# A masked aggregation on one core: x in two 12-bit parts against word masks that ScalarE spreads, in place of three bf16 parts against fp8 masks

## The diff under test

- x is split into two parts instead of three: the upper 20 bits of the word (`x_top`, by VectorE, then copied to `x_hi` by GpSimd) and the exact rest (`x_lo`, by GpSimd). Both are float32r, and so are the masks: `maskT` holds one 32-bit word for each entry. A half takes 16 matmuls of 512 columns.
- VectorE converts every chunk from int32 to bytes (`min` then `mult`). There is no pairing: each chunk is transposed by itself.
- ScalarE reads the transposed bank as fp8 (e5m2) with a stride of four bytes and spreads it to float32r words, and sums the entries on the way (`accum_out`). These sums replace `seen` in the check.
- The bias enters through a 512-column bf16 matmul (`spread`) ahead of each projection instead of through `x_bias`, which is gone; VectorE adds x itself.
- `adj` has six places instead of eight, x four instead of five. The transposes stand two halves ahead of their products. The first chunks are no longer loaded and converted by half chunks.

```diff
-    NADJ = 8
-    NX = 5
+    NADJ = 6
+    NX = 4
...
-        maskT = sb("maskT", [P, NMT, J, O, P, WORD], fp8)
+        maskT = sb("maskT", [P, NMT, J, WORD, OP], fp32r)
+        x_top = sb("x_top", [P, TILES, D], u32)
+        x_hi = sb("x_hi", [P, 2, TILES, D], fp32r)
+        x_lo = sb("x_lo", [P, 2, TILES, D], fp32r)
...
+        def part_products(part, slot, places, bank, first, last_part):
+            n = (places.stop - places.start) * OP
             for t in range(TILES):
...
+                last = nc.tensor.matmul(h_ps[:, bank, 0:n], (x_hi, x_lo)[part][:, slot, t, :],
+                                        maskT[:, places, t // WORD, t % WORD, :],
+                                        start=(first and t == 0), stop=(last_part and t == TILES - 1))
+
+        def spread_bias(y, tiles):
+            n = tiles.stop - tiles.start
+            nc.tensor.matmul(y[:, 0:n, :], spread[:, :], bias_parts[:, 0:n, :], start=True, stop=False)
...
+            def expand(u):
+                act.wait_ge(turned, u + 1)
+                if u >= NMT:
+                    act.wait_ge(multiplied, u - NMT + 1)
+                nc.scalar.activation(maskT[:, u % NMT], turned_codes(u % NTP), ACT.Copy,
+                                     accum_out=counts[:, u:u + 1]).then_inc(expanded, 1)
...
+            for hf in range(HALVES - 1):
+                if hf >= 1:
+                    copy_half(hf - 1)
+                for u in (2 * hf + 3, 2 * hf + 4):
+                    if u < UNITS:
+                        expand(u)
+                if hf >= 2:
+                    finish_half(hf - 2)
...
+            def convert(u):
+                dve.wait_ge(adj_loaded[u % NADJ], 16 * (u // NADJ + 1))
+                if u >= NMASK:
+                    dve.wait_ge(turned, u - NMASK + 1)
+                nc.vector.tensor_scalar(mask[:, u % NMASK], adj_sb[:, u % NADJ].bitcast(u32), CAP, SET,
+                                        ALU.min, ALU.mult).then_inc(masked, 1)
...
+            for hf in range(HALVES - 1):
+                for u in (2 * hf + 5, 2 * hf + 6):
+                    if u < UNITS:
+                        convert(u)
+                if hf % 2 == 0 and hf // 2 + 1 < B:
+                    top(hf // 2 + 1)
+                if hf >= 1:
+                    add_half(hf - 1)
+                    measure_half(hf - 1)
+                if hf >= 2:
+                    finish_half(hf - 2)
...
+            for hf in range(HALVES - 1):
+                if 2 * hf + 4 < UNITS:
+                    turn(2 * hf + 4)
+                hi_products(hf)
+                if 2 * hf + 5 < UNITS:
+                    turn(2 * hf + 5)
...
+                if hf >= 1:
+                    project_half(hf - 1)
+                lo_products(hf)
```

More of the change, by code:

```diff
@@ L13 @@
 CH = 4
[L14 to L19, removed]
+SET = 60.0
+CAP = 2.0
+FULL = 2048.5
+TOP_BITS = 0xFFFFF000
 def relational_layer(nc, x, adj, weight, bias, out):
-    fp32, bf16, fp8 = mybir.dt.float32, mybir.dt.bfloat16, mybir.dt.float8e4
-    code = mybir.dt.float8e3
-    i32, u32 = mybir.dt.int32, mybir.dt.uint32
+    fp32, fp32r, bf16 = mybir.dt.float32, mybir.dt.float32r, mybir.dt.bfloat16
+    code = mybir.dt.float8e5
+    i32, u32, u8 = mybir.dt.int32, mybir.dt.uint32, mybir.dt.uint8
     ALU, ACT, AX = mybir.AluOpType, mybir.ActivationFunctionType, mybir.AxisListType
@@ L33, in relational_layer @@
     O = TILES // CH
+    OP = O * P
     HT = 2 * O
@@ L88, in relational_layer @@
         out_sb = sb("out_sb", [P, B, TILES, D], fp32)
-        h_all = out_sb[:, B - R:B]
-        seen = sb("seen", [P, BANK], u32)
         above = sb("above", [P, 2], fp32)
-        warm = sb("warm", [P, BANK], mybir.dt.float32r)
-        scratch = sb("scratch", [P, 1], fp32)
+        warm = sb("warm", [P, BANK], bf16)
+        scratch = sb("scratch", [P, R * CH + 2], fp32)
+        act_scratch = sb("act_scratch", [P, R * CH + 1], fp32)
         flag = sb("flag", [1, 1], i32)
+        h_all = adj_sb[:, CH:CH + 2].rearrange("d n w -> d (n w)").bitcast(fp32).rearrange(
+            "d (r t p) -> d r t p", r=R, t=TILES)
         h_ps = pb("h_ps", [P, NBANK, BANK], fp32)
@@ L100, in relational_layer @@
         weights_loaded = sem("weights_loaded")
+        bias_cleared = sem("bias_cleared")
         bias_loaded = sem("bias_loaded")
+        bias_split = sem("bias_split")
         const_set = sem("const_set")
+        warm_set = sem("warm_set")
+        scratch_set = sem("scratch_set")
         x_loaded = [sem(f"x_loaded{s}") for s in range(NX)]
[L104 to L108, removed]
         adj_loaded = [sem(f"adj_loaded{s}") for s in range(NADJ)]
         masked = sem("masked")
-        pair_made = sem("pair_made")
         turned = sem("turned")
[L113 to L117, removed]
+        expanded = sem("expanded")
+        topped = sem("topped")
+        hi_made = sem("hi_made")
+        lo_made = sem("lo_made")
         multiplied = sem("multiplied")
@@ L160, in upper @@
         def upper(values):
-            return values.bitcast(bf16).rearrange("p t (d two) -> p t two d", two=2)[:, :, 1, :]
+            return values.bitcast(bf16).rearrange("p (d two) -> p two d", two=2)[:, 1, :]
         def load_adj(eng, b, ch, slot, done):
@@ L170, in store, with take_top, take_lo, turn_words @@
             eng.dma_start(out_p[b][:, tiles.start * D:tiles.stop * D], flat(out_sb[:, place, tiles])).then_inc(done, 16)
[L172 to L186, removed]
+        def take_top(x_slot, done):
+            nc.vector.tensor_scalar(flat(x_top[:, :]), flat(x_sb[:, x_slot]).bitcast(u32), TOP_BITS, None,
+                                    ALU.bitwise_and).then_inc(done, 1)
+        def take_lo(eng, x_slot, slot, done):
+            eng.tensor_tensor(flat(x_lo[:, slot]), flat(x_sb[:, x_slot]), flat(x_top[:, :]).bitcast(fp32),
+                              ALU.subtract).then_inc(done, 1)
+        def turn_words(of, bank, done):
             words = of.bitcast(fp32).rearrange("p (o k j) -> p o j k", o=O, j=J)
             for j in range(J):
-                for o in tiles:
+                for o in range(O):
                     place = (j * O + o) * P
@@ L192, in turn_words, with turned_codes @@
             last.then_inc(done, 1)
[L194 to L208, removed]
+        def turned_codes(bank):
+            return tp_ps[:, bank].bitcast(code).rearrange("k (j q e) -> k j e q", j=J, e=WORD)
+        def part_products(part, slot, places, bank, first, last_part):
+            n = (places.stop - places.start) * OP
             for t in range(TILES):
[L210 to L213, removed]
-            return last
+                last = nc.tensor.matmul(h_ps[:, bank, 0:n], (x_hi, x_lo)[part][:, slot, t, :],
+                                        maskT[:, places, t // WORD, t % WORD, :],
+                                        start=(first and t == 0), stop=(last_part and t == TILES - 1))
+            return last
+        def spread_bias(y, tiles):
+            n = tiles.stop - tiles.start
+            nc.tensor.matmul(y[:, 0:n, :], spread[:, :], bias_parts[:, 0:n, :], start=True, stop=False)
         def project(h_of, y, relations, tiles, done, by):
@@ L218, in project @@
                 for r in range(relations):
-                    last = nc.tensor.matmul(y[:, n, :], h_of(r)[:, s], w_sb[:, r, :],
-                                            start=(r == 0), stop=(r == relations - 1))
+                    last = nc.tensor.matmul(y[:, n, :], h_of(r)[:, s], w_sb[:, r, :], start=False,
+                                            stop=(r == relations - 1 and s == tiles.stop - 1))
             last.then_inc(done, by)
@@ L273, in load_batch @@
                 if b >= NX:
-                    sp.wait_ge(multiplied, CH * (b - NX + 1))
-                    sp.wait_ge(biased, b - NX + 1)
+                    sp.wait_ge(added, CH * (b - NX + 1))
                 load_x(sp, b, b % NX, x_loaded[b % NX])
[L278 to L283, removed]
-            load_batch(0)
-            load_piece(1, 0)
-            load_piece(1, 1)
-            for u in range(PIECED, UNITS):
+            load_unit(0)
+            load_batch(0)
+            load_unit(1)
+            sp.wait_ge(bias_cleared, 1)
+            for q in PARTS:
+                sp.dma_start(bias_rows[q:q + 1, :], bias.unsqueeze(0)).then_inc(bias_loaded, 16)
+            sp.dma_start(w_sb[:, 0, :], weight[0]).then_inc(weights_loaded, 16)
+            for u in range(2, UNITS):
                 load_unit(u)
-                if u == CH:
-                    sp.dma_start(bias_sb[:, :], bias.unsqueeze(0).to_broadcast([P, D])).then_inc(bias_loaded, 16)
-                    sp.dma_start(w_sb[:, 0, :], weight[0]).then_inc(weights_loaded, 16)
+                if u % CH == 1 and u // CH + 1 < B:
+                    load_batch(u // CH + 1)
                 if u == 3:
                     load_batch(1)
-                if u > 1 and u % CH == 1 and u // CH + 1 < B:
```

(132 more changed lines are left out.)

269 lines of the change are left out of this document (68 added, 201 removed).

## The program it belongs to

```python
# x (8, 1024, 128) fp32; adj (8, 1024, 1024) int32; weight (4, 128, 128); bias (128,)
rel_ids = jnp.arange(1, R + 1)                        # R = 4
masks = (adj[None] == rel_ids[:, None, None, None]).astype(x.dtype)
h = jnp.einsum('rbnm,bmd->rbnd', masks, x)
y = jnp.einsum('rbnd,rdo->bno', h, weight) + bias
out = layernorm(x + y)                                # over the last axis, eps 1e-5, no affine
```

## The kernel as it stood

| | before |
|---|---|
| time, median of 3 | 136.88 us (136.84 to 136.92) |
| profiled execution: its own time | 135.64 us |
| profiled execution: span | 133.9 us |
| busy: PE / DVE / ACT / POOL | 119.4 / 100.2 / 78.4 / 71.5 us |
| 40 to 60 us: busy PE / DVE / ACT / POOL | 19.92 / 19.36 / 15.45 / 14.14 us |
| 40 to 60 us: moved by DMA | 419 GB/s |
| 97 to 110 us: moved by DMA | 117 GB/s |
| HBM read / written | 37.88 / 4.19 MB |
| granted clock of TensorE, 40 to 122 us | 1.00 |
| one half on VectorE behind the masks: add, 4 statistics, 4 aggregations, variance, 2 normalized tiles | 0.68, 0.87, 0.38, 0.18, 0.60 us |
| 128x512 copied from PSUM by ScalarE; its 2 normalized tiles of a half | 0.60; 0.86 us |

### Profiler output for the unedited kernel

One profiled execution on the slowest core, in us unless ns is written; L12 is line 12 of the kernel. 1 busy time (PEld: TensorE's weight loads), 2 busy tenths in 40 slices (PEclk: granted clock), 3 DMA queues, 4 the chain that ended last, 5 costly groups with the idle time before them and its releaser, 6 DMA issues.

```text
span 133.9 us, 2116 instructions
## 1 busy us (share of the span) xinstructions
PE 119.4 (89%) x675; PEld 73.2 (55%) x675; DVE 100.2 (75%) x274; ACT 78.4 (59%) x81; POOL 71.5 (53%) x79
## 2 busy tenths in 40 slices
PE   5884879949979999999999999999999999999920
PEld 4553668714526474746464646464656555567810
DVE  1487333177429999999999897969699999967871
ACT  3004862682699786959494949494949494123050
POOL 3000009950903995599379919990964559705260
PEclk9999999995999999999999999999999999999997
DMA  4999969999999999999999999999961200300322
GB/s 109 415 436 423 416 237 423 421 431 412 427 423 420 417 411 426 416 421 423 415 422 411 428 414 423 418 421 415 411 279 54 109 0 5 126 31 0 159 78 86
DMA packets 7788, 42.23 MB, mean 315 GB/s; under 512 B 864, under 2 KB 1376, under 8 KB 3936
## 3 DMA queue, kind: packets, MB, share of 16 engines
q1 hardware_dynamic: 7776, 42.08, 76.8%
HBM read 37.88 MB, written 4.19 MB: 314 GB/s over the span
## 4 chain that ended last, share of the span: by engine, by line
PE 63%; DMA 16%; ACT 5%; SPq 5%; DVE 5%; issue 2%; POOL 2%; POOLq 0%; DVEq 0%; ACTq 0%
PE h_ps L212 49%; DMA adj_sb<-in_adj_dram 16%; PE y_ps L219 9%; PE tp_ps L191 5%; ACT mask L183 4%; SPq L164 2%; POOL scale L237 2%; SPq L279 1%; DVE paired L492 1%; DVE stats L225 1%; SPq L167 1%; DVE total L509 1%; ACT h_sb L416 0%; DVE mean_var L230 0%; DVE out_sb L241 0%
## 5 line engine op out<-in xcount | busy, mean ns | idle before, releaser
L183 ACT ACTIVATE mask<-adj_sb 128x2048 fp8e3<-128x2048 int32 x30 | 55.9, 1902 | 14.3 <-DMA adj_sb<-in_adj_dram 14.3
L212 PE MATMUL h_ps<-maskT,x_sb 128*128 128x512 fp8e4 (+1 forms) x152 | 32.9, 359 | 3.5 <-DVE maskT L199 2.9
L212 PE MATMUL h_ps<-maskT,x_fine 128*128 128x512 fp8e4 (+1 forms) x152 | 32.0, 352 | 0.4 <-DVE x_fine L176 0.4
L212 PE MATMUL h_ps<-maskT,x_rest 128*128 128x512 fp8e4 (+1 forms) x152 | 32.2, 353 | 0.0
L179 POOL TENSOR_TENSOR x_bias<-x_sb,bias_sb 128x1024 f32<-128x1024 f32 x8 | 21.3, 2660 | 18.1 <-DMA bias_sb<-in_L_gnn_bias_dram 18.1
L199 DVE TENSOR_SCALAR maskT<-tp_ps 128x512 uint32<-128x512 uint32 x30 | 19.4, 683 | 11.4 <-PE tp_ps L191 11.4
L492 DVE SCALAR_TENSOR_TENSOR paired<-mask 128x512 uint32<-128x512 uint32 x13 | 20.3, 1562 | 6.6 <-ACT mask L183 6.1
L212 PEld LDWEIGHTS h_ps<-maskT,x_sb 128*128 128x128 bf16 x152 | 14.4, 97 | 19.0 <-DVE maskT L199 3.3
L356 POOL TENSOR_SCALAR minus_mean<-mean_var 128x4 f32<-128x4 f32 (+1 forms) x16 | 3.1, 195 | 37.2 <-DVE var_eps L234 21.4
L212 PEld LDWEIGHTS h_ps<-maskT,x_rest 128*128 128x128 bf16 x152 | 14.8, 98 | 11.5 <-DVE x_rest L173 0.3
L212 PEld LDWEIGHTS h_ps<-maskT,x_fine 128*128 128x128 bf16 x152 | 14.6, 96 | 11.8 <-DVE x_fine L176 0.7
(11 more groups left out here) (31 smaller groups left out, 63.8 us busy)
## 6 DMA issues: line engine op xcount, KB each, us to landing
adj_sb<-in_adj_dram SPq DMA_DIRECT2D x30, 1024.0 KB, 18.2
x_sb<-in_x_dram SPq DMA_DIRECT2D x8, 512.0 KB, 18.2
out_dram<-out_sb SPq DMA_DIRECT2D x7, 512.0 KB, 12.9
adj_sb<-in_adj_dram SPq DMA_DIRECT2D x4, 512.0 KB, 5.2
out_dram<-out_sb SPq DMA_DIRECT2D x1, 256.0 KB, 2.0
out_dram<-out_sb SPq DMA_DIRECT2D x2, 128.0 KB, 1.9
bias_sb<-in_L_gnn_bias_dram SPq DMA_DIRECT2D x1, 64.0 KB, 14.7
w_sb<-in_L_gnn_weight_dram SPq DMA_DIRECT2D x1, 64.0 KB, 14.5
```

What stands on the lines that cost most here:

```text
L183: nc.scalar.activation(mask[:, slot % NMASK].bitcast(code), adj_sb[:, slot % NADJ], ACT.Copy, scale=CODE, saturate=False).then_inc(done, 1)
L212: last = nc.tensor.matmul(h_ps[:, bank, 0:n], x_t, m_t, start=(part == 0 and t == 0), stop=(part == PARTS - 1 and t == TILES - 1))
```

## A guess before measuring

TensorE, the bound before, no longer leads alone; VectorE with waits for GpSimd sets about 6.1 us a half. Last conversion near 101 us, its transposes, 12 us of products and projections and an 8 us tail: span 122, time 125 (118.5 to 134).

## Timing with the edit

Run time went down by 5.5%.

| | before | after |
|---|---|---|
| time, median | 136.86 us (136.83 to 136.92) | 129.54 us |
| ratio, 95% interval | | 0.9451 (0.9421 to 0.9481) |
| profiled execution: its own time, span | 135.64, 133.9 us | 129.43, 127.7 us |
| busy: PE / DVE / ACT / POOL | 119.4 / 100.2 / 78.4 / 71.5 us | 104.4 / 90.5 / 85.1 / 79.4 us |
| one half in the steady stretch | 6.8 us (70.61 - 63.84, from TensorE's chain) | 6.2 us ((99.2 - 49.9) / 8, from VectorE's adds) |

One of the four executions of the changed kernel, at 181.09 us with a mean clock of 0.564, is left out of the ratio but stands in the median of 129.54 us; the other three took 129.0 to 129.65 us, with a median of 129.43.

The account below looks back on a forecast made before the run.

Parts of the forecast that it names:

- Float32r matmuls run as fast as bf16 ones: On TensorE, 512-column float32r matmuls were to take about the bf16 0.226 us each, giving a half of 5.7 us.
- VectorE's conversion to bytes keeps its fast rate: On VectorE, converting two chunks was to take about 1.25 us each, within 5.5 us of work a half.
- the slow rival: VectorE's two-operation conversion runs at half speed, 2.3 us a chunk: 8.2 us a half, about 152 us; slower overall had 0.11.
- ScalarE is just below the others: ScalarE's spreading, copy and normalizing were to take 5.3 us a half, more if the sum costs extra.
- A half takes 6.1 us, because GpSimd's large operations hold VectorE's fast ones up by 0.6: VectorE's 5.5 us of work a half plus 0.6 us waiting for GpSimd's large operations: about 6.1 us.
- The loads, 5.6 us a half, are near but not the limit: Loading two chunks and half a batch of x, 2.36 MB at 419 GB/s, was to take 5.6 us a half.
- Last chunk converted near 101 us, then its transposes and 12 us of products, to about 114: Near the end: last conversion near 101 us, then its transposes and 12 us of products and projections.
- A tail of 8 us: At the kernel's end, behind the last products and projections, 8 us more were expected until the span ends.
- Span 122, time 125: The whole kernel: profiled span 122 us and time 125 us, with a range of 118.5 to 134.

## Afterwards

### Why the prediction was right, and where it was off

The forecast was faster, 125 us within 118.5 to 134; measured were 129.54 us, a ratio of 0.9451 (0.9421 to 0.9481). The main cause of the gain is that the third bf16 part is gone: eight of 24 matmuls of 512 columns a half, 1.80 us of 6.8. Put back as a third float32r group in 15 halves it costs 21.9 us (151.45). That run is 14.6 us above the kernel before: so much the rest of the change costs with TensorE as the bound, which leaves the 7.3 us gained. Counted in TensorE's own rows, the third part was 27 us (15 halves of 1.80). About 10 of them are spent again on four more transposes and the bias in each half (0.47 + 0.22), and some 10 more on halves that now wait (6.2 us against the 5.8 of TensorE's work), on a longer end (11.0 us against 6.7) and on slightly slower products.

- *Float32r matmuls run as fast as bf16 ones*: right. Eight take 1.86 us against 1.80; a half adds up to 5.78 us of TensorE time, forecast was 5.7.
- *VectorE's conversion to bytes keeps its fast rate*: right, 1.27 us a chunk, forecast 1.25; the slow rival (2.3 us a chunk, 152 us) did not occur.
- *ScalarE is just below the others*: right. Spreading takes 1.88 us and the sum 0.20 more; without the sum the kernel takes the same 129.52 us.
- *A half takes 6.1 us, because GpSimd's large operations hold VectorE's fast ones up by 0.6*: the pace was right, 6.03 us over 13 halves and 6.2 in the steady stretch, but the reason only in small part, and so the agreement is in part luck. The larger piece is a ring of waits the forecast did not have: conversion, transposes, projection, add, statistics, normalizing, next conversion. With the projection moved ahead of the second transposes the kernel takes 127.18 us, 2.4 less. The contention is real: with GpSimd's split cut to 8 of 1024 columns it takes 128.05, and both together 124.97, 4.6 less. But alone it is 0.1 us a half (1.5 us in 15), not the 0.6 that the forecast put in. In the steady stretch it shows on short variance steps, of 0.17 us alone, which grow to 0.5 us in the changed kernel and to 1.49 with the projection first, and not on the conversions; only two conversions near the start were held (1.53 and 2.35 us against 1.23).
- *The loads, 5.6 us a half, are near but not the limit*: right. With half the bytes of adj the pace stays at 6.02 us a half and the time falls by 1.2 us, all at the start.
- *Last chunk converted near 101 us, then its transposes and 12 us of products, to about 114*: the conversion ended at 103.2 us and the last product at about 116.7, so these 13.5 us were nearly right (forecast 13). Of the 2.2 us at the conversion about 1.1 are the pace: from 33.8 us to the last one, 11 steps took 6.2 us each in place of 6.1. The rest lies in the start and was not taken apart.
- *A tail of 8 us*: this is the term that was most off; it is 11.0 us. The forecast gave no source for its 8; the kernel before had 6.7. The general path behind the check is never run, but TensorE must branch over it, and the change writes it out four times in place of a looped body: the branch takes 3.65 us against 0.37, and it ends at 127.35 us of a span of 127.7. Without the body the kernel takes 127.01 us, 2.5 less. Another 0.9 us or somewhat less are VectorE's list, which with less work on TensorE becomes the chain at the end: with an earlier projection of the last half but one the kernel takes 128.65 us.
- *Span 122, time 125*: the span was 127.7, 5.7 us more (2.2 + 0.5 + 3.0 of the steps above), but the forecast put 3 us between span and time where 1.8 were measured, and 1.7 in the profiled execution before. That the time was off by 4.5 and not by 5.7 is luck.

With the projection first, the earlier projection at the end and the looped body back, all three, it takes 123.38 us: the kernel is 6.2 us faster than as changed and 9.7% faster than before. The pieces measured one by one add up to nearly that: 2.4 + 0.9 + 2.5 = 5.8.

What stays open: how much code a branch may span before it becomes slow. One body is fast and two are slow; nothing between was tried. Nor is it shown why GpSimd's power loses to a conversion that starts behind it, nor what made the kernel 1.1 us slower when ScalarE took over GpSimd's copies of the upper part.

### What to carry to other kernels

When the bounding engine gets lighter, draw the lists of two engines side by side and look for a ring: here one line in the wrong order (a projection behind transposes that wait for the same engine that waits for the projection) cost 2.4 us, though the fullest engine, TensorE, worked only 47.4 of 49.4 us. Look also at what code a change adds to a path that never runs: here TensorE's jump over it became 3.3 us longer, at the very end. Idle time on a third engine is not yet a reason to give it work: a copy moved from GpSimd to a ScalarE that was idle for a third of the span cost 1.1 us. And read more of a group than its median: with the projection first the variance steps had a median of 0.17 us, and yet they were 6.8 us longer in all than 17 such steps.

### What the hardware showed that was not expected

- TensorE's branch took 0.37 us over one body of the general path, 3.72 over two and 3.65 over four (3.33 to 3.79 in the nine profiled kernels with four), and 0.22 over almost none. The other engines' branches took 0.05 to 0.07 us. One of the two instruction queues of the profile (q14) carried 7 or 8 packets in every run with the slow branch and 6 in every run with the fast one. The Trainium skill, page "Runtime: NRT & Kernel Launch", section "Instruction fetch mechanics", says that a taken branch to a target outside the fetched window must first fetch it; the step from one body to two and the added packets agree with that.
- GpSimd and VectorE can hold each other up in both directions, but not in every operation. A subtraction of two tensors on GpSimd held a 0.17 us VectorE step until its own end (1.49 us, both ending within 0.03 us), while the statistics and aggregations beside it kept their 0.87 and 0.38 us. The Trainium skill, page "SBUF — State Buffer", section "Who interferes with whom", calls the pair of ports an exclusive lock, and the trace agrees for the variance step.
- The other direction was costlier in busy time: GpSimd's power on four numbers a partition took 3.34 us, against 1.07 with no conversion beside it, when two of VectorE's conversions began 0.12 us after it, and 3.94 when the 0.68 us operation that takes the upper part of x stood behind them. The same section of that page says, of VectorE's two-port mode, that whoever issues first gets the shared pair for the whole instruction; here the power started first and still lost, and the conversions took their usual 1.2 us, so the measurement decides. How the power uses the ports was not tried.
- In the changed kernel the granted clock was 0.5 (1.2 GHz) from about 9 to 22.6 us. The warm-up matmuls had ended at 6.2 us, and TensorE, waiting for chunks, was busy only 1.1 of the 4 us from 9 to 13. The first eight products took 3.19 us in it and 2.1 later. With matmuls in these gaps the clock stayed at 1.0 and the time did not fall.
